# Normalization chains shared between GpSimd and Vector, Scalar making two of the mixing stage's norms, and straight tail writes

### What does this kernel compute?

```python
# 1: token mixing, one 256 x 256 map for all heads
m = xh.mean(axis=(0, 1)); angle = clip(m @ m.T, -pi, pi)
attn = softmax(sin(angle * 0.5) ** 2); out = einsum('ij,bhjd->bhid', attn, xh)
# 2: three 128 x 128 matmuls, then tanh
h = tanh(((x @ weight) @ aux1) @ aux2 + bias)
# 3: 16 heads, rotary, causal product of two score maps, times v, output projection
pattern = where(causal, s1 / D * (s2 / D), 0.0); y = einsum('bhqk,bkhd->bqhd', pattern, v) @ Wout.T
# 4: a shared expert, and one of 32 routed experts a token, by argmax
out = swiglu(x, shared) + swiglu(x * sigmoid(top_logit), routed[argmax(x @ gate_w)])
```

### What was edited?

- `rstd_and_shift` (GpSimd: add eps, negate the mean, power, multiply) becomes `inverse_spread` (GpSimd: add eps, power) and `shift_of` (Vector: -mean * rstd in one instruction). Means, mixing and routing use both; the last stage had no shift and keeps its two GpSimd instructions.
- Mixing: norms 2 and 3 (n2, n3) are applied by Scalar instead of Vector, and Vector instead of Scalar copies the transposed tiles out of PSUM. The orders on all engines are new, the mixed and tanh rows have statistics of their own, and there are two pipeline steps more on TensorE, one more on the others.
- Routing: Vector's `shift_of` stands between the place and the choice of the expert.
- Tail writes: the row numbers are all loaded first, then the writes are issued in a row; they no longer wait for the scatters, which are waited for behind them.

```diff
+def inverse_spread(pool, turn, moments, rstd, minus_half, spread, done):
+    pool.tensor_scalar(rstd, moments[:, :, 1], EPS, None, ALU.add).then_inc(spread, 1)
+    pool.wait_ge(spread, turn + 1)
+    pool.tensor_tensor(rstd, rstd, minus_half[:, 0:rstd.shape[-1]], ALU.pow).then_inc(done, 1)
+def shift_of(dve, moments, rstd, shift, done):
+    dve.scalar_tensor_tensor(shift, moments[:, :, 0], -1.0, rstd, op0=ALU.mult, op1=ALU.mult).then_inc(done, 1)
...
 # means, Vector, turn t
-                wait_apart(dve, rstd_done, t - 1, passed)
...
+                if hi >= 1:
+                    dve.wait_ge(pow_done, t)
+                    shift_of(dve, moments[:, q], rstd[:, q, :], shift[:, q, :], rstd_done)
...
 # mixing, GpSimd, turn t
-                if lo <= ADD2 and ADD1 <= hi:
-                    scale_norms(added, pool, t - ADD1, q, minus_half, passed)
+                if lo <= MEASURE3 and MEASURE1 <= hi:
+                    i = t - MEASURE1
+                    wait_apart(pool, n2_done, min(i - 1, NU) if isinstance(i, int) else i - 1, passed)
+                    wait_apart(pool, n3_done, i - 4, passed)
+                    wait_apart(pool, plain["measured"], i + 1, passed)
+                    inverse_spread(pool, i, plain["moments"][:, par], plain["rstd"][:, par, :], minus_half, plain["var_eps"], plain["powed"])
                 if lo <= ADD1 <= hi:
                     u = t - ADD1
                     pool.wait_ge(mixed_n_done, u + 1)
                     pool.tensor_tensor(x_sb[:, unit_cols(u)], x_sb[:, unit_cols(u)], mixed_n[:, q, :], ALU.add).then_inc(x1_done, 1)
-                if lo <= MEASURE3 and MEASURE1 <= hi:
-                    scale_norms(plain, pool, t - MEASURE1, par, minus_half, passed, shifted=False)
...
+                if lo <= ADD2 - ADD1:
+                    if lo == MIX:
+                        wait_apart(pool, mixed_measured, t + 1, passed)
+                    if ADD2 - ADD1 <= hi:
+                        wait_apart(pool, tanh_measured, t - (ADD2 - ADD1) + 1, passed)
+                    inverse_spread(pool, t, added["moments"][:, par], added["rstd"][:, par, :], minus_half, added["var_eps"], added["powed"])
...
 # mixing, Scalar, turn t: n2, n3, mixed_n, tanh, tanh_n
-                    act.copy(n2T[:, q, :], n2T_ps[:, :]).then_inc(n2T_sb, 1)
+                    act.wait_ge(plain["scaled"], u + 1)
+                    for k in range(TILES):
+                        scale, shift = scale_and_shift(plain, q, 0, k)
+                        last = act.activation(n2[:, q, k * D:(k + 1) * D], rows(u)(k), ACT.Identity, bias=shift, scale=scale)
...
 # routing, Vector, between the place and the choice
+                if lo <= MEASURE and ADD <= hi:
+                    wait_apart(dve, norms["powed"], t - ADD + 1, passed)
+                    shift_of(dve, norms["moments"][:, q], norms["rstd"][:, q, :], norms["shift"][:, q, :], norms["scaled"])
...
 # tail writes
-            for p in range(2):
-                engine.wait_ge(scattered[p], NU // 2 * TILES * 16)
...
-            with engine.Fori(0, mine // 4, 1) as four:
-                for start in load_values(nc, name, tables[0:1, bass.ds(four * 4 + first, 4)], NE * ROOM):
-                    engine.dma_start(rows[bass.ds(start, P), :], zeros[:, :]).then_inc(tails_in[half], 16)
+            for start in load_values(nc, name, tables[0:1, first:first + mine], NE * ROOM):
                 engine.dma_start(rows[bass.ds(start, P), :], zeros[:, :]).then_inc(tails_in[half], 16)
+            for p in range(2):
+                engine.wait_ge(scattered[p], NU // 2 * TILES * 16)
```

More of the change, by code:

```diff
@@ L201, in turn @@
             def turn(t, par, lo, hi):
[L202 to L205, removed]
-                wait_apart(dve, rstd_done, t - 1, passed)
[L207 to L211, removed]
+                q = (par + 1) % 2
+                if lo == 0:
+                    dve.wait_ge(x_in[par], (t - par) * 8 + 16)
+                    for k in range(TILES):
+                        last = dve.bn_stats(stats[:, par, k, :], x_sb[:, bass.ds(t * W + k * D, D)])
+                    last.then_inc(bn_done, 1)
+                    wait_apart(dve, bn_done, t + 1, passed)
+                    for k in range(TILES):
+                        last = dve.bn_aggr(moments[:, par, k, :], stats[:, par, k, :])
+                    last.then_inc(moments_done, 1)
+                if hi >= 1:
+                    dve.wait_ge(pow_done, t)
+                    shift_of(dve, moments[:, q], rstd[:, q, :], shift[:, q, :], rstd_done)
+            turns(dve, turn, NU, 1)
             dve.wait_ge(total_done, NU - 1)
@@ L235, in turn @@
                 wait_apart(pool, norm_done, t - 1, passed)
-                rstd_and_shift(pool, t, moments[:, par], rstd[:, par, :], shift[:, par, :], minus_half,
-                               moments_done, var_eps, pow_done, rstd_done, passed)
+                wait_apart(pool, moments_done, t + 1, passed)
+                inverse_spread(pool, t, moments[:, par], rstd[:, par, :], minus_half, var_eps, pow_done)
             turns(pool, turn, NU, 0)
@@ L280, in _ @@
             last.then_inc(map_step, 1)
[L283 to L297, removed]
 def norm_buffers(nc, ctx, name, groups):
@@ L320, in measure_norms @@
     last.then_inc(counted, 1)
-    wait_apart(dve, norms["scaled"], turn - 1, passed)
     wait_apart(dve, counted, turn + 1, passed)
@@ L369, in phase_mix_and_tanh @@
         plain = norm_buffers(nc, ctx, "b_plain", 2)
+        mixed_stats = sb("mixed_stats", [P, TILES, 6])
+        tanh_stats = sb("tanh_stats", [P, TILES, 6])
         mixed_n = sb("mixed_n", [P, 2, W])
@@ L385, in phase_mix_and_tanh, with rows @@
             sem("b_" + n) for n in ("mixed", "mixedn", "x1", "n2", "n2T", "n2Tsb", "h", "tanh", "tanhn", "x2", "n3", "n3T", "n3Tsb"))
+        mixed_counted, mixed_measured, tanh_counted, tanh_measured = (
+            sem("b_" + n) for n in ("mixcount", "mixmeas", "tanhcount", "tanhmeas"))
         block = ctx.enter_context(nc.Block())
-        MIX, ADD1, MEASURE1, TANH, ADD2, MEASURE3, KEEP = 0, 1, 2, 3, 4, 5, 6
-        SKEW = KEEP
+        MIX, ADD1, MEASURE1, TANH, ADD2, MEASURE3, NORM3, KEEP = 0, 1, 2, 3, 4, 5, 6, 7
+        LATE = 1
+        def rows(u):
+            return lambda k: x_sb[:, bass.ds(u * W + k * D, D)]
         @block.sync
@@ L409, in turn @@
                 q = (par + 1) % 2
-                if lo <= TANH <= hi:
-                    u = t - TANH
+                if lo <= KEEP + LATE <= hi:
+                    u = t - KEEP - LATE
+                    pe.wait_ge(n3_done, u + 1)
+                    wait(pe, n3T_sb, u)
+                    for k in range(TILES):
+                        last = pe.transpose(n3T_ps[:, k * P:(k + 1) * P], n3[:, par, k * D:(k + 1) * D], ident[:, :])
+                    last.then_inc(n3T_done, 1)
+                if lo <= TANH + LATE <= hi:
+                    u = t - TANH - LATE
                     wait(pe, tanh_done, u - 1)
                     for i in range(2):
-                        pe.matmul(h_ps[q][:, :], lhsT=ones_row[:, :], rhs=bias_parts[:, i, :, :].rearrange("o k f -> o (k f)"),
+                        pe.matmul(h_ps[par][:, :], lhsT=ones_row[:, :], rhs=bias_parts[:, i, :, :].rearrange("o k f -> o (k f)"),
                                   start=(i == 0), stop=False, skip_group_check=True)
+                    pe.wait_ge(n2_done, u + 1)
+                    wait(pe, n2T_sb, u)
+                    for k in range(TILES):
+                        last = pe.transpose(n2T_ps[:, k * P:(k + 1) * P], n2[:, par, k * D:(k + 1) * D], ident[:, :])
+                    last.then_inc(n2T_done, 1)
+                    pe.wait_ge(n2T_sb, u + 1)
+                    for k in range(TILES):
+                        last = pe.matmul(h_ps[par][:, k * D:(k + 1) * D], lhsT=n2T[:, par, k * P:(k + 1) * P], rhs=chain[:, :],
+                                         start=False, stop=(k == TILES - 1), skip_group_check=True)
+                    last.then_inc(h_done, 1)
                 if lo == MIX:
@@ L425, in turn @@
                     last.then_inc(mixed_done, 1)
[L426 to L447, removed]
+            turns(pe, turn, NU, KEEP + LATE)
         @block.vector
@@ L465, in _, with moments_of @@
             dve.wait_ge(moments_set, 1)
-            def rows(u):
-                return lambda k: x_sb[:, bass.ds(u * W + k * D, D)]
+            def moments_of(u, stats, target, counted, measured, rows_of):
+                for k in range(TILES):
+                    last = dve.bn_stats(stats[:, k, :], rows_of(k))
+                last.then_inc(counted, 1)
+                wait_apart(dve, counted, u + 1, passed)
+                for k in range(TILES):
+                    last = dve.bn_aggr(target[:, k, :], stats[:, k, :])
+                last.then_inc(measured, 1)
@@ L470, in turn @@
             def turn(t, par, lo, hi):
                 q = (par + 1) % 2
```

(77 more changed lines are left out.)

### What does the profiler show before the change?

One profiled execution on the slowest core, in us unless ns is written; L12 is line 12 of the kernel. 1 busy time (PEld: TensorE's weight loads), 2 busy tenths in 40 slices (PEclk: granted clock), 3 DMA queues, 4 the chain that ended last, 5 costly groups with the idle time before them and its releaser, 6 DMA issues. The chain is left out here.

```text
span 1120.2 us, 24984 instructions
## 1 busy us (share of the span) xinstructions
PE 852.5 (76%) x6840; PEld 568.8 (51%) x6841; DVE 737.2 (66%) x2258; ACT 538.0 (48%) x1113; POOL 660.3 (59%) x767
## 2 busy tenths in 40 slices
PE   5578676457999999999997545655169999988884
PEld 1155454334666666666665335544135656654442
DVE  5337888633888888888886447777624444437776
ACT  6514555312667667776775336656134444421110
POOL 6357777743788888888886236777400000028885
PEclk8766888555999999999997855565579999989997
DMA  5000000014677767777776176552232222212222
GB/s 159 6 25 1 0 0 1 0 61 156 219 247 255 264 237 255 243 250 251 242 261 212 48 225 199 176 169 71 84 102 72 75 70 75 75 41 71 76 76 66
DMA packets 127406, 143.28 MB, mean 128 GB/s; under 512 B 12929, under 2 KB 79874, under 8 KB 127362
## 3 DMA queue, kind: packets, MB, share of 16 engines
q1 hardware_dynamic: 104114, 122.19, 33.6%
q10 hardware_dynamic: 19152, 12.17, 3.5%
q0 software_dynamic: 4096, 8.40, 2.7%
HBM read 79.79 MB, written 50.33 MB: 116 GB/s over the span
## 5 line engine op out<-in xcount | busy, mean ns | idle before, releaser
L730 DVE TENSOR_TENSOR prod<-s_ps,second_sb 128x1024 f32<-128x1024 f32 x192 | 232.6, 1219 | 32.2 <-PE yT_ps L687 18.7
L794 ACT COPY second_sb<-s_ps 128x1024 f32<-128x1024 f32 x192 | 194.3, 1012 | 96.4 <-PE s_ps L668 91.3
L1434 POOL DMA_INDIRECT f_routed<-expert_results,f_place_at x64 | 69.8, 1091 | 216.3 <-DVE f_place_at L1390 198.9
L768 POOL TENSOR_SCALAR_AFFINE_SELECT prod<-prod 128x512 f32<-128x512 f32 (+1 forms) x192 | 151.1, 787 | 71.8 <-DVE prod L730 69.0
L643 PE MATMUL job_ps<-n_sb,wproj 128*128 (+1 forms) x512 | 159.7, 438 | 16.6 <-DVE rot_parts L722 11.8
L668 PE MATMUL s_ps<-queries,keys 32*128 32x256 f32 (+1 forms) x2048 | 111.8, 314 | 19.4 <-ACT second_sb L794 13.0
L722 DVE TENSOR_TENSOR rot_parts<-job_ps,rot_table 128x512 f32<-128x512 f32 x128 | 88.1, 688 | 56.1 <-PE job_ps L643 51.1
L643 PEld LDWEIGHTS job_ps<-n_sb,wproj 128*128 128x128 f32 x512 | 94.6, 206 | 50.2 <-DVE rot_parts L722 21.3
L668 PEld LDWEIGHTS s_ps<-queries,keys 32*128 32x128 f32 x2048 | 77.2, 192 | 71.3 <-ACT second_sb L794 41.2
L1275 DVE TENSOR_TENSOR hid<-gu_ps,silu 128x256 f32<-128x256 f32 x95 | 40.3, 425 | 99.5 <-ACT silu L1299 99.5
L687 PE MATMUL yT_ps<-prod,vpad 128*32 128x256 f32 (+1 forms) x2048 | 100.2, 338 | 2.2 <-POOL prod L768 2.2
(11 more groups left out here) (179 smaller groups left out, 1600.3 us busy)
## 6 DMA issues: line engine op xcount, KB each, us to landing
split_parts<-split SPq DMA_DIRECT2D x64, 512.0 KB, 3.5
queries<-split_parts SPq DMA_DIRECT2D x96, 256.0 KB, 3.3
keys<-split_parts SPq DMA_DIRECT2D x96, 256.0 KB, 4.3
xs<-expert_rows SPq DMA_DIRECT2D x95, 64.0 KB, 1.8
expert_results<-res ACTq DMA_DIRECT2D x95, 64.0 KB, 1.6
x_sb<-in_L_attn_x SPq DMA_DIRECT2D x16, 256.0 KB, 2.8
xT<-n_sb SPq DMA_DIRECT2D x32, 128.0 KB, 4.7
yT<-n_sb SPq DMA_DIRECT2D x16, 256.0 KB, 2.5
```

The source lines that it names most:

```text
L730: dve.tensor_tensor(prod[:, pair, piece, :, :], s1_ps[k % 2][:, :, :], second[:, k % 2, :, :], ALU.mult).then_inc(prod_done, 1)
L768: pool.affine_select(tile, tile, pattern=[[0, 2 * PIECE // width], [1, P]], compare_op=ALU.is_ge, fill=0.0, base=0, channel_multiplier=-1) ...
L794: act.copy(second[:, k % 2, :, :], s2_ps[:, :, :]).then_inc(second_out, 1)
L1434: pool.indirect_dma_start(out=routed[:, par, k * D:(k + 1) * D], out_offset=None, in_=results[:, :], in_offset=bass.IndirectOffsetOnAxis(a ...
```

### What were the times without the change?

| what | us |
|---|---|
| time, median of three (1119.68 to 1120.2) | 1120.06 |
| the profiled execution: its time, and its span | 1121.91, 1120.2 |
| busy: PE, DVE, ACT, POOL | 852.5, 737.2, 538.0, 660.3 |
| means: GpSimd's turns, from 5.69 to 40.26 | 34.6 |
| mixing: one turn on GpSimd, 102.15 to 111.05 | 8.90 |
| routing: one turn on GpSimd, 710.11 to 718.57 | 8.46 |
| routing: tables ready (800.42) to the first load of expert rows (820.04) | 19.6 |

### What was expected?

The prediction took the kernel as a row of stages, each bound by its own cycle between engines. Means -7, mixing -10, routing +9 and tail writes -4.5 sum to -12.5 us: 1107.5 us, range 1098 to 1116.

### What happened to the run time?

Run time went down by 1.7%.

The changed kernel takes 1100.08 us (median of four, 1099.43 to 1102.08), against 1119.87 us before (1119.44 to 1120.2): 19.8 us less, a ratio of 0.9827 (0.9811 to 0.9843). The profiled execution was the fastest of the four, 1099.43 us with a span of 1097.7; the one profiled before took 1121.91 us, 2.0 above its median.

The account below looks back on a forecast made before the run.

Parts of the forecast that it names:

- Means: First stage: without negate and multiply on GpSimd, Scalar's four activations set a turn of about 1.75 us; 7 us saved.
- Mixing: Mixing stage: turn from 8.9 to 8.1 us on average, 0.8 less in twelve turns; 10 us saved.
- longer drain: Mixing stage: one pipeline turn more at the end.
- The loop: Mixing cycle: add and power 2.1, shift 0.3, mixed_n 1.5, tanh 0.6, tanh_n 1.65, x add 1.3: about 7.5 us.
- the mean of 8.1: Mixing turn: about 7.5 us by the cycle; TensorE needs 5.4 at high clock, over 9 at low; 8.1 taken on average.
- Routing: Routing stage: Vector now waits for GpSimd's power; turn from 8.45 to 9.2 us, 0.8 more in twelve turns; 9 us lost.
- The 2 us at the stage's end: Routing stage: 2 us more at the end, besides the longer turns.
- the early turns: Routing stage: 2 us less in the first four turns.
- Tail writes: Tail writes: 16 took 11.15 us with register loads between groups; straight and earlier they end some 4.5 us sooner.
- the earlier start: Tail writes: they no longer start after the scatters landed; part of the 4.5 us, with no size of its own.
- The forecast's worst case, 1123 us: Mixing bound by TensorE at its low clock gains nothing, routing turn grows by 1.6 us: 1123 us.

### Why was the prediction right and where it was off?

The forecast was 1107.5 us in a range of 1098 to 1116; 1100.08 was measured, so the direction and the range held, and the gain was 19.8 us instead of 12.5. The main cause of the outcome is the mixing stage. Its turn fell from 8.95 to 7.74 us, since GpSimd's chain is shorter, its second power is made while Scalar works, and Scalar instead of Vector applies two norms. That is 19.5 us less in the trace, and with the new mixing stage alone in the old kernel 16.3 us less by the medians (1102.54 against 1118.84).

- **Means: 7 us were forecast, from a turn of 1.75 us set by Scalar.** 5.8 came, with a turn of 1.84: Scalar's 1.65, and about 0.2 us in which it waits for Vector's shift. The first mixing matmul came at 56.7 and 57.3 us in the two kernels with the old chain here, and at 51.1 to 51.5 in the six with the new one.
- **Mixing: 10 us were forecast, from a turn of 8.1 and a longer drain. This is the term that was mis-sized; 19.5 came.** The loop was right: with TensorE at its high clock the turn was 7.47, forecast 7.5. Its own terms don't add up to 10 either: twelve turns of 0.8 are 9.6, and the longer drain would have to come off that. Three things were off. First, the mean of 8.1 was taken because TensorE would need over 9 us at its low clock. Already in the kernel before, a turn at a granted clock of 0.50 throughout had TensorE busy for 7.96 us; after, none of the eleven steady turns was granted less than 0.78. With 0.78 or 0.79, the turn stayed at 7.45 where the mixing matmuls were the slow ones, and reached 8.27 where slow h matmuls delayed tanh; the mean was 7.74. Second, nothing was counted for the fill of the pipeline, where 4.8 us came in this trace (1.9 in another kernel with the same mixing stage). Third, the drain, forecast longer by a pipeline turn, got 1.4 us shorter.
- **What in the stage made the gain.** The new order of GpSimd and the move of two norms to Scalar work only together. With the plain power put back behind the first x add the kernel took 1139.09 us, with the norms put back on Vector 1133.09, both slower than before the change; the other engines kept their new orders there, and no other order for Vector was tried. With GpSimd's long chain put back (add, negate, power, multiply) the kernel took 1110.03 and the stage 161.6 us, against 153.8 to 156.6 in three kernels with the short one. So the short chain is worth 5 to 8 us by the stage and 10 by the kernel's medians; order and division of work together are the rest, and the runs don't settle the split more closely.
- **Why Vector's relief counts for more than its sum.** The forecast took an operation's length as fixed. In the kernel with the norms on Vector the shift of the plain norms, 0.17 us at its shortest, took 1.11 (median of 19), and four tiles of a norm 2.17 instead of 1.10 in one turn of its trace (from 110.03 to 113.42), both beside an addition to x on GpSimd, and Vector closed the turn at 10.4 us. With GpSimd's adds replaced by memsets, which read nothing, the shift took 0.17 in all 19 cases and the turn was 9.6; the norm's tiles stayed long, so for them the cause is read from the overlap alone. The changed kernel has the same long shift (1.21 us at 109.63, beside an x add at 109.54), but Vector has room for it (84.19 us busy in the 98 from 82 to 180), and the norms, now on Scalar, always take 0.48 to 0.51 us a tile. The Trainium skill, "SBUF — State Buffer", section "Who interferes with whom", says that a Vector instruction with two SBUF inputs contends with a GpSimd instruction that reads SBUF, not with one that only writes it; the measurement with memsets agrees, 0.167 us against 1.108.
- **Routing: 9 us of loss were forecast, from a turn of 9.2.** 6.8 came in the trace, with a turn of 9.05, for the reason given: Vector waits for the power (1.28 us) between the place and the choice. Vector's part from the logits copy to the last aggregate took 6.5 us and not 6.85. With the old chain put back in routing alone the turn was 8.42 and the kernel took 1088.61 us, 11.5 less than the changed one. The 2 us at the stage's end were 0.4, and the early turns saved 0.3 instead of 2: the first three saved 1.6, and the fourth, in which an expert is first chosen, took 8.70 us instead of 7.45.
- **Tail writes: 4.5 us were forecast, 4.7 came.** It is the straight issue (16 writes in 8.20 us on Scalar's queue, which ends last, instead of 12.96); the earlier start, which the forecast named as well, gave 0.5. From the tables to the first load took 18.6 and 19.6 us with the old writes, and 14.1 to 15.0 in six kernels with the new ones.
- **The forecast's worst case, 1123 us,** doesn't follow from its terms: nothing gained in mixing and 1.6 us more in each of twelve routing turns give 1120 - 7 - 4.5 + 19 = 1128. The range doesn't rest on it.

### What carries over to other kernels?

Draw the loop that closes a pipeline's turn across engines, by what each step waits for, and take out of it what only stands there by program order; but an engine beside the loop has to have room for it, and its own order can close a longer one. A shorter chain on one engine isn't free when the other half lands in the middle of another engine's order: in routing the same split that helped mixing cost 6.8 us, and with the old chain put back there the kernel was the fastest of all, 1088.61 us. Before work is put on Vector beside GpSimd, look at the lengths of small operations there: a 128 x 8 shift that takes 0.17 us in one place and 1.1 in another is being held.

### What did the runs show of the hardware?

- A Vector scalar_tensor_tensor of 128 x 8 took 0.17 us alone, and 1.11 us as the median of 19 where it stands next to a GpSimd tensor_tensor of 128 x 512 (1.26 us); in two turns it ends 0.03 to 0.04 us behind the add (108.55 and 108.52, 110.84 and 110.80). Next to a GpSimd memset of the same length it took 0.17.
- A Vector tensor_scalar of 128 x 128 float32, 0.33 us alone, took up to 1.40 us in the kernel with GpSimd's adds and up to 1.43 in the one with memsets. The Trainium skill, "SBUF — State Buffer", section "Who interferes with whom", says that tensor_scalar can enter a two-port mode, in which it contends with GpSimd and the second to come is blocked for the whole instruction; the long tiles beside memsets agree, with those numbers, but don't show the mode.
- With 17 row numbers loaded together SyncE had its first write 2.2 us after the tables, and the 17 writes took 8.64 us, 0.51 each; with loads of four between them it was 11.15 / 16 = 0.70 each.
